# Accumulating scatters of one expert's tiles, two in flight, with a full stop where an expert begins

**Profiler page.** How to read it: one execution, slowest core, us unless ns; L and a number is a source line. 1 busy time by engine, 2 the same in 40 slices (tenths; PEclk the granted TensorE clock), 3 DMA queues, 4 the chain that set the end, 5 groups by cost and what they waited for, 6 DMA issues and landing times.

```text
span 469.7 us, 8407 instructions
## 1 busy us (share of the span) xinstructions
PE 334.7 (71%) x2170; PEld 209.8 (45%) x2179; DVE 274.8 (59%) x759; ACT 212.3 (45%) x352; POOL 298.9 (64%) x428
## 2 busy tenths in 40 slices
PE   1447468755874788156269999989998999999910
PEld 1435346644563556036154555444454444444400
DVE  3785999899999996864943443433334333433300
ACT  2765778647874798076401333222322232222310
POOL 1674348954895489838842667666767677667641
PEclk9958879678979597676577999999999999999975
DMA  8636514751472126425312465665556655655652
GB/s 275 223 114 233 171 45 137 265 184 45 136 265 94 45 98 216 165 63 203 114 44 72 71 114 91 99 106 107 96 94 107 106 102 95 109 110 94 95 80 28
DMA packets 33362, 57.67 MB, mean 123 GB/s; under 512 B 2944, under 2 KB 13440, under 8 KB 33344
## 3 DMA queue, kind: packets, MB, share of 16 engines
q0 software_dynamic: 8896, 21.31, 25.7%
q1 hardware_dynamic: 24448, 36.15, 23.0%
HBM read 38.71 MB, written 18.74 MB: 122 GB/s over the span
## 4 chain that ended last, share of the span: by engine, by line
issue 24%; POOL 16%; DVE 12%; POOLq 9%; PE 4%; DMA 3%; ACT 0%; DVEq 0%; ACTq 0%
POOL gate_cell L944 8%; POOLq L1051 7%; DVE arena L538 3%; DMA out<-arena 2%; POOL arena L1069 2%; POOL out L1078 1%; DVE arena L525 1%; POOL arena L1058 1%; DVE arena L452 1%; DVE bank L406 1%; DVE bank L459 1%; POOL arena L1055 1%; POOL arena L967 1%; PE bank L1235 1%; PE bank L1229 1%
## 5 line engine op out<-in xcount | busy, mean ns | idle before, releaser
L1107 PE MATMUL bank<-consts,arena 128*128 128x128 f32 x384 | 70.2, 338 | 37.6 <-ACT arena L830 12.3
L944 POOL TENSOR_TENSOR gate_cell<-consts 128x1 f32<-128x1 f32 x127 | 45.6, 359 | 66.1 <-DMA out<-arena 51.8
L1107 PEld LDWEIGHTS bank<-consts,arena 128*128 128x128 f32 x384 | 55.7, 172 | 50.8 <-issue 28.4
L1229 PE MATMUL bank<-w,arena 128*128 x156 | 60.4, 387 | 11.4 <-issue 11.3
L1078 POOL DMA_INDIRECT out<-arena x39 | 63.1, 1619 | 7.8 <-issue 3.8
L1230 PE MATMUL bank<-w,arena 128*128 x156 | 60.1, 386 | 0.0
L778 DVE COPY arena<-bank 128x256 int32<-128x256 int32 x39 | 16.6, 425 | 67.0 <-PE bank L1258 67.0
L930 ACT ACTIVATE arena<-bank,arena 128x512 f32<-128x512 f32 x39 | 26.7, 685 | 54.6 <-POOL gate_cell L944 54.6
L764 DVE COPY arena<-bank 128x512 int32<-128x512 int32 x39 | 27.0, 691 | 40.8 <-PE bank L1223 40.8
L1058 POOL DMA_INDIRECT arena<-rows,arena x41 | 42.5, 1037 | 6.4 <-issue 0.7
L917 ACT ACTIVATE arena<-bank 128x256 f32<-128x256 f32 x39 | 14.9, 383 | 68.8 <-PE bank L1235 68.8
(11 more groups left out here) (140 smaller groups left out, 744.8 us busy)
## 6 DMA issues: line engine op xcount, KB each, us to landing
arena<-in_L_ffn_w SPq DMA_DIRECT2D x24, 512.0 KB, 4.5
arena<-in_x SPq DMA_DIRECT2D x7, 1024.0 KB, 7.6
rows<-arena SPq DMA_DIRECT2D x4, 1056.0 KB, 4.2
arena<-in_fside_BxS2xS SPq DMA_DIRECT2D x4, 1024.0 KB, 6.4
out<-arena SPq DMA_DIRECT2D x4, 1024.0 KB, 6.8
arena<-in_ctx SPq DMA_DIRECT2D x4, 512.0 KB, 3.5
arena<-in_x SPq DMA_DIRECT2D x4, 256.0 KB, 3.6
arena<-rows,arena POOLq DMA_INDIRECT x41, 3.8
```

Source lines behind the costliest of these rows:

```text
L944: return nc.gpsimd.tensor_tensor(gate_cell[:, c:c + 1], one, one, ALU.mult)
L1107: ins = nc.tensor.transpose(ps[:, i * P:(i + 1) * P], src[:, i, c * P:(c + 1) * P], ident)
L1229: nc.tensor.matmul(ps, lhs(0, c), rhs(c, 0), start=c == 0, stop=False)
```

**Old kernel.**

- time, median of 3 runs: 471.15 us (469.74 to 472.77)
- the profiled execution's own time: 471.48 us
- its span in the profile: 469.7 us
- TensorE matmul (PE) busy: 334.7 us, 71%
- VectorE (DVE) busy: 274.8 us, 59%
- ScalarE (ACT) busy: 212.3 us, 45%
- GpSimd (POOL) busy: 298.9 us, 64%
- 39 scatters, line 1078, on POOL: 63.1 us, 1,619 ns each

**Computes.**

```python
# x: 2048 tokens x 512, f32; 8 experts, hidden size 256
xt = layernorm(x)
logits = xt @ w_router
top_vals, top_idx = top_k(logits, 2)
probs = softmax(top_vals, axis=1)
w = zeros((N, E)).at[arange(N)[:, None], top_idx].add(probs)
h = silu(einsum('nc,ecf->enf', xt, w1)) * einsum('nc,ecf->enf', xt, w3)
y = einsum('enc,ne->nc', einsum('enf,efc->enc', h, w2), w)
out = x + tanh(g_ffn) * y
```

**Modification.** A scatter of tile g now waits for a count read from a table, `t_turn`. The two buffers have a semaphore each. In a tile that does not begin an expert the count leaves the scatter of tile g-1 out; in one that begins an expert it takes it in. ScalarE waits for the scatters of the same buffer. VectorE makes the table in six short steps, and one more step changes the lists of the tiles that lie past the last expert. The loop has two tiles ahead of it and five behind it, in place of one and two, and two gathers whose rows nobody read are no longer made.

```diff
         def tiles(eng, body):
-            body(0, 0)
-            with eng.Fori(0, (TILES - 3) // AHEAD) as turn:
-                for k in range(1, AHEAD + 1):
+            for g in range(2):
+                body(g, g % AHEAD)
+            with eng.Fori(0, (TILES - 4) // AHEAD) as turn:
+                for k in range(2, AHEAD + 2):
                     body(turn * AHEAD + k, k % AHEAD)
-            body(TILES - 2, (TILES - 2) % AHEAD)
-            body(TILES - 1, (TILES - 1) % AHEAD)
+            for g in range(2 + (TILES - 4) // AHEAD * AHEAD, TILES):
+                body(g, g % AHEAD)
...
+    f[:, C_TURN:C_TURN + TCOLS] = 16 * ((np.arange(TCOLS) + 1) // 2) - 16
...
-            nc.vector.tensor_scalar(t_list, tmp_t, -1.0, float(E * LT - 1), ALU.add, ALU.min).then_inc(r_tables, 1)
+            step(nc.vector.tensor_scalar(mirror, tmp_t, -1.0, 2.0 * E * LT, ALU.mult, ALU.add))
+            nc.vector.scalar_tensor_tensor(t_list, tmp_t, -1.0, mirror, ALU.add, ALU.min).then_inc(r_tables, 1)
...
+            step(nc.vector.scalar_tensor_tensor(begins, fst, 1.0, tiles1, ALU.add, ALU.is_equal))
...
+            step(nc.vector.scalar_tensor_tensor(begins, begins, 16.0, consts[:, C_TURN:C_TURN + TCOLS], ALU.mult, ALU.add))
+            nc.vector.tensor_scalar(t_turn, begins, 16.0, None, ALU.max).then_inc(r_turns, 1)
...
                 act.wait_ge(y_ps, g + 1)
-                if not isinstance(g, int) or g >= 1:
-                    act.wait_ge(yo_free, g)
+                if not isinstance(g, int) or g >= 2:
+                    act.wait_ge(scattered[s], (g - s) * 8)
                 act.wait_ge(wcol_done, g + 1)
...
-                nc.gpsimd.tensor_copy(idx_s[:, s:s + 1], list_column(g)).then_inc(idx_s_done, 1)
+                nc.gpsimd.tensor_copy(idx_s[:, q_:q_ + 1], list_column(g)).then_inc(idx_s_done, 1)
                 pool.wait_ge(idx_s_done, g + 1)
                 pool.wait_ge(y_sb, g + 1 + 2)
-                if isinstance(g, int) and g == 0:
-                    passed(2)
-                else:
-                    pool.wait_ge(scattered, g * 16)
-                    passed(2).then_inc(yo_free, 1)
-                pool.indirect_dma_start(out_rows, bass.IndirectOffsetOnAxis(idx_s[:, s:s + 1], 0), yo[s], None,
-                                        compute_op=ALU.add).then_inc(scattered, 16)
+                if isinstance(g, int) and g == 1:
+                    pool.wait_ge(r_turns, 1)
+                if not isinstance(g, int) or g >= 1:
+                    turn = pool.value_load(nth(t_turn[0:1, :], g), min_val=16, max_val=8 * TCOLS)
+                    pool.wait_ge(scattered[1 - s], turn)
+                passed(2)
+                pool.indirect_dma_start(out_rows, bass.IndirectOffsetOnAxis(idx_s[:, q_:q_ + 1], 0), yo[s], None,
+                                        compute_op=ALU.add).then_inc(scattered[s], 16)
```

More of the change, by code:

```diff
@@ L43 @@
 C_MAG = C_G1 + TCOLS
-C_NMAG, C_HALF, C_NHALF, C_E, C_IE, C_END = (C_MAG + n for n in (1, 2, 6, 10, 14, 14 + E))
+C_NMAG, C_HALF, C_NHALF, C_E, C_IE, C_TURN = (C_MAG + n for n in (1, 2, 6, 10, 14, 14 + E))
+C_END = C_TURN + TCOLS
 H_ID, H_TRI, H_ONE, H_PRE, H_SUM, H_IOTA, H_TOK, H_IT, H_END = 0, 128, 256, 384, 416, 424, 552, 680, 696
@@ L180, in build @@
         slots = carve([E * LT], u32)
-        idx_g, idx_s = carve([AHEAD], u32), carve([2], u32)
+        idx_g, idx_s = carve([AHEAD], u32), carve([AHEAD], u32)
         wcols = carve([TCOLS])
-        t_expert, t_wcol, t_list = carve([TCOLS], i32), carve([TCOLS], i32), carve([TCOLS], i32)
+        t_expert, t_wcol, t_list, t_turn = (carve([TCOLS], i32) for _ in range(4))
         te, incl, ones8 = carve([E]), carve([E]), carve([E])
         ended, ended_te = carve([TCOLS, E]), carve([TCOLS, E])
-        cnt, fst, tmp_t = carve([TCOLS]), carve([TCOLS]), carve([TCOLS])
+        cnt, fst, tmp_t, begins, mirror = (carve([TCOLS]) for _ in range(5))
         ident = consts[:, C_ID:C_ID + P]
@@ L251, in build @@
         oh_ready, slots_last = sem("oh_ready"), sem("slots_last")
+        r_turns = sem("r_turns")
         r_tables, r_slots = sem("r_tables"), sem("r_slots")
-        yo_free = sem("yo_free")
         idx_g_done, idx_s_done = sem("idx_g_done"), sem("idx_s_done")
@@ L258, in build @@
         hhi_ready, hlo_ready, hT_ps, hT_sb = sem("hhi_ready"), sem("hlo_ready"), sem("hT_ps"), sem("hT_sb")
-        y_ps, y_sb, scattered = sem("y_ps"), sem("y_sb"), sem("scattered")
+        y_ps, y_sb = sem("y_ps"), sem("y_sb")
+        scattered = [sem(f"scattered{s}") for s in range(2)]
         def full(eng, b, use):
@@ L710, in _ @@
             nc.vector.memset(cells[:, 24:25], 0.0).then_inc(y_sb, 2)
-            nc.vector.memset(cells[:, 25:26], 0.0).then_inc(yo_free, 1)
             nc.vector.memset(cells[:, 26:27], 0.0).then_inc(rows_st, 1)
@@ L757, in _ @@
             nc.vector.tensor_tensor(slots, bank[0][:, 0:E * LT], flat(slot_sum[:, :, :]), ALU.add).then_inc(r_slots, 1)
+            step(nc.vector.scalar_tensor_tensor(begins, fst, 1.0, tiles1, ALU.add, ALU.is_equal))
+            step(nc.vector.tensor_scalar(te[:, E - 1:E], te[:, E - 1:E], LT - (TILES - NTOK * 2 // P) + 0.5, None, ALU.is_ge))
+            step(nc.vector.tensor_scalar(tmp_t, cnt, float(E), te[:, E - 1:E], ALU.is_ge, ALU.mult))
+            step(nc.vector.tensor_tensor(begins, begins, tmp_t, ALU.max))
+            step(nc.vector.scalar_tensor_tensor(begins, begins, 16.0, consts[:, C_TURN:C_TURN + TCOLS], ALU.mult, ALU.add))
+            nc.vector.tensor_scalar(t_turn, begins, 16.0, None, ALU.max).then_inc(r_turns, 1)
             dve.wait_ge(r_tables, 1)
@@ L1084, in _ @@
             for q_ in range(AHEAD):
-                pool.wait_ge(gathered[q_], 16 * ((TCOLS - 1 - q_) // AHEAD + 1))
-            pool.wait_ge(scattered, 16 * TILES)
+                pool.wait_ge(gathered[q_], 16 * ((TILES - 1 - q_) // AHEAD + 1))
+            for s in range(2):
+                pool.wait_ge(scattered[s], 16 * ((TILES + 1 - s) // 2))
         @block.tensor
```

**Estimate beforehand.** The scatter chain, not TensorE, was taken to bound the expert stage. 26 us gained, less 6 us for stops and at most 0.5 us for table steps, leaves some 20 us: 451 us expected, between 441 and 461.

**After the run.** The kernel now needs 1.6% less time.

| | before | after |
|---|---|---|
| time, median | 471.96 us (469.74 to 473.6, 4 runs) | 464.92 us (464.0 to 465.74, 4 runs) |
| ratio | | 0.9844, 95% interval 0.9803 to 0.9886 |
| the profiled execution's own time | 471.48 us | 465.67 us |
| its span | 469.7 us | 463.9 us |
| first scatter issued, last scatter issued | 260.19, 460.78 us | 261.12, 452.32 us |

The account below looks back on a forecast made before the run.

Parts of the forecast that it names:

- the chain of scatters: Expert stage: each scatter waits for the one before to land; this sets the pace, 5.28 us a cycle over 38 cycles.
- TensorE could go at 4.55: Expert stage: before the buffers were full, TensorE went from tile to tile in 4.55 us, so it did not set the pace.
- GpSimd needs 3.96 + 0.41 + 0.2 = 4.6 us a tile: Changed loop: GpSimd's own work, register load and waits per tile; 38 x (5.28 - 4.6) = 26 us gained.
- The 3.96 us: GpSimd's own work in a cycle of the kernel before; the other 1.42 us of 5.38 wait for the landing.
- The load with its waits: Behind GpSimd's index copy, where nothing hides them: register load 0.41 us, waits around it some 0.2 us, per tile.
- The stops: Tiles that begin an expert: about eight keep the old cycle, 5.38 instead of 4.6, giving back 6 us if nothing absorbs them.
- The wait for the scatter two back: ScalarE's eviction of a tile: landing takes about as long as GpSimd's 4.6 us, so this wait should never bind.
- two scatters in flight slow each other: Rival C of the experiments, in the changed loop: landing longer than 4.8 us wherever two overlap; no chance given.
- The way to the other side: Register load behind a fresh semaphore costs 1.9 us, not 0.41; cycle 6.0 us, time about 498 us; slower by over 1%: 0.04.

**Why the forecast had the side right and the size wrong.**

**The main cause.** The change gained 7 us and not 20 because, once the landing of a scatter was no longer waited for, GpSimd's own work of a tile set the pace, and that work had become longer: 5.10 us a tile in place of the forecast 4.6. It is 4.31 us from one release (the small instruction ahead of a scatter) to the end of the next tile's index copy, where the forecast had 3.96, and 0.73 to 0.81 us from there to the next release, where it had 0.6. The second part holds the load of the count, made behind the last waits of the tile. With the load made earlier and all else as changed, the cycle fell from 5.11 to 4.67 us and the kernel took 457.5 us; with the load made twice the cycle rose to 5.65 us and the kernel took 484.2 us.

**What bounds the stage.** The forecast said that the chain of scatters, one landing after the other, set the pace of 5.28 us a tile. That held: with a stop in every tile (a scatter that waits for the landing of the one before) the changed kernel kept the old interval, 5.26 us. It also said that TensorE could go at 4.55, and GpSimd at about as much. No run came down to that: the fastest loop, 4.67 us with the load made earlier, is still GpSimd's own 4.31 and 0.37.

**The step that failed: "GpSimd needs 3.96 + 0.41 + 0.2 = 4.6 us a tile".** The tile took 5.10 us. Two parts of the sum were too small, the first by 0.35 us, the second by 0.1 to 0.2.

- The 3.96 us, from one release to the end of the index copy, were read in a trace where the landing was being waited for. There the scatter starts 0.34 us after the release, which came at 443.05:

```profile
443.39 1.62 POOL L1078 DMA_INDIRECT out<-arena  x1
```

  Without that wait it starts 0.70 us after it, and the same stretch is 4.31 us (332.96 to 337.28 is 4.32 in one tile). The 0.36 us are read here as work of the sequencer on the scatter's instruction. While the release is held by the landing, that work is done during the wait; taking the wait away brings it to light. The trace shows both in one kernel: 0.34 where an expert begins, 0.70 elsewhere, with the scatter 0.80 to 0.84 us behind the sequencer's last record before the release in both of the tiles compared. The wait hides the work only where it stands on the release itself. With the load made earlier the sequencer itself waited for the landing, and its scatters started 0.70 us after the release in the loop's stops as well. The Trainium skill, "Perfetto Trace Analysis", section "DMA Instruction — SWDGE (GPSIMD)", draws the sequencer decoding an instruction and pushing it to a queue in which it waits for its semaphores, free for the next one meanwhile; the two figures agree with it.
- The load with its waits was taken as 0.6 us: 0.41 from the sequencer's share of a line in the chain, 33 us over 80 loads, and 0.2 for the waits. But the records of that line sum to 52.5 us, of which the chain holds only 33, and 40 of them lie beneath a running instruction of GpSimd. Behind the copy the gap is 0.73 to 0.81 us; 0.37 of it stays when the load is made earlier, and a second load adds 0.54. The Trainium skill, "DMA: Bandwidth & Descriptors", section "Latency and other measured facts", gives a load of this kind a floor of about 600 ns; the 0.54 us measured here lies a little under it, and the measured figure counts.

**The stops.** Forecast: about eight, 0.8 us each, 6 us. They are ten. Nine lie among the first 34 intervals, at 5.30 us against 5.10, under 2 us together; there the term was too large because the cycle beside them did not fall to 4.6. The tenth, among the last tiles, took 5.48 us against 3.1. With the load made earlier the nine took 5.68 us against 4.69, 9 us together. A stop is dear only when the rest is fast. It cannot simply be left out: the Trainium skill, "DMA: Bandwidth & Descriptors", section "Rules for kernel authors", says that an accumulating DMA reads its destination and writes it later, so that another write to the same bytes in between is lost. No run here let such adds overlap.

**What the forecast did not see.** The last four intervals gained 6.7 us of the 9.4, because tiles without a gather come round in 3.1 us once they need not wait for the landing; the 34 intervals before them gained 2.7. The forecast gave all 38 the same 4.6 us. And it put the two gathers that went away at nothing: with them gone the drain, GpSimd's instruction at the end of its program, takes 6.44 us and not 3.70. So the loop's 2.7 us were lost again in the drain, and that the kernel became faster at all rests on the last four tiles; to that extent the right side was luck. The kernel before with the new loop alone, and so without the two gathers, had the drain of 6.44 us and took 476.3 us against 472.6, one run each. With the two gathers put back into the changed kernel the drain was 3.71 us again, but the last four intervals took 2.4 us longer, and the kernel 467.5 us in one run. The wait for the scatter two back, which "should never bind", was no limit in the loop, but in the last tile it held ScalarE up to 449.87 us and so made the last interval 4.20 us.

**The rivals.** That two scatters in flight slow each other is not seen: they land after 4.9 us in the median, before after 4.8. In the loop they hardly overlap, since the next one is issued 5 us later; but with the load made earlier two were issued 2.24 us apart in the tail and landed after 4.94 and 4.88 us. The way to the other side that was named, a load of 1.9 us behind a fresh semaphore and a cycle of 6.0, did not come true: no run shows a load of that price, one load more adds 0.54 us, and the cycle was 5.10.

**What stays open.** It stays open why the drain is longer with fewer DMAs, and whether TensorE's 4.55 us would be the next limit. Whether the 0.36 us between release and scatter can be hidden again while no landing is waited for was not tried; that they are the sequencer's work on the scatter is read from the records, and no run took that work away.

**What to carry to other kernels.**

Before a wait is removed, ask what the engine and its sequencer do during it: the durations of the steps behind a wait are read too short in a trace where the wait covers their preparation. A register load belongs ahead of the last waits of a tile, where an instruction already queued on the engine covers it; here one moved line was worth about as much as the change itself. But look at which record the wait then stands on: with the load moved, the loop's stops cost 0.38 us more each (5.68 us in place of 5.30). And where the profile names a DMA as the releaser, check its landing time against the gap: a gap that ends before the DMA can have landed has another cause.

**What the runs showed of the hardware.**

- In the loop of the changed kernel an index-driven scatter started 0.70 us after its release where the release followed the sequencer's last record by 0.10 us, and 0.34 us after it in the stops, where the release was held by the landing. With the load made earlier, where the sequencer's own record waited for the landing, it was 0.70 us in the loop's stops too.
- A register load with its steps costs GpSimd 0.54 us when nothing covers it, and nothing measurable under a 1.3 us wait (median interval 5.26 us with the load, 5.27 without).
- Two scatters of 128 rows issued 2.24 us apart landed after 4.94 and 4.88 us; the median of that kernel's 39 is 4.9.
- GpSimd's drain at the end of the program took 3.70 us with 80 index-driven DMAs in two kernels, and 6.44 us with 78 in five.
